# Routing weights of the last four expert pairs by way of HBM, silu in place in its bank

**Profiler page.** How to read it: one execution, slowest core, us unless ns; L and a number is a source line. 1 busy time by engine, 2 the same in 40 slices (tenths; PEclk the granted TensorE clock), 3 DMA queues, 4 the chain that set the end, 5 groups by cost and what they waited for, 6 DMA issues and landing times.

```text
span 46.9 us, 754 instructions; the slowest of 8 cores (46.1 to 46.9 us)
## 1 busy us (share of the span) xinstructions
PE 40.5 (86%) x232; PEld 30.4 (65%) x232; DVE 31.7 (67%) x120; ACT 22.8 (49%) x45; POOL 27.4 (58%) x36
## 2 busy tenths in 40 slices
PE   0999907799998979996999999999999999999500
PEld 0333304479954667493999878868898889899300
DVE  2206798659349999999716999899960975386300
ACT  0075088644307999403306849549712949233200
POOL 4950649201999072092490039999999999990000
PEclk9999999999999999999999999999999999999999
DMA  0489999975000000000000000000000000000060
GB/s 0 93 255 146 235 298 236 304 284 213 11 0 0 0 0 0 7 0 0 14 0 0 0 0 0 0 0 0 0 0 0 0 0 0 14 0 0 0 216 7
DMA packets 1667, 2.74 MB, mean 58 GB/s; under 512 B 336, under 2 KB 1248, under 8 KB 1664
## 3 DMA queue, kind: packets, MB, share of 16 engines
q1 hardware_dynamic: 1056, 2.29, 17.7%
q10 hardware_dynamic: 608, 0.40, 2.8%
HBM read 2.44 MB, written 0.26 MB: 57 GB/s over the span
## 4 chain that ended last, share of the span: by engine, by line
PE 60%; DVE 20%; DMA 7%; ACT 3%; issue 3%; POOL 2%; POOLq 0%
PE bank L764 9%; PE bank L760 9%; PE bank L761 8%; DMA xin<-x 7%; PE bank L670 5%; PE bank L833 4%; PE bank L807 4%; PE bank L829 4%; PE bank L830 4%; PE bank L676 4%; DVE bn L378 3%; DVE xf L524 3%; DVE att L507 2%; DVE gw_diag L467 2%; PE bank L665 2%
## 5 line engine op out<-in xcount | busy, mean ns | idle before, releaser
L654 PE MATMUL bank<-warm 128*128 128x512 bf16 x32 | 9.8, 440 | 1.1 <-DVE warm L372 1.1
L366 POOL TENSOR_TENSOR h_lo<-hfull,h_hi 128x512 fp32r<-128x512 f32 x7 | 8.8, 1296 | 0.1
L760 PE MATMUL bank<-xft_hi,gu_hi 128*128 128x512 f32 (+1 forms) x20 | 7.4, 373 | 0.0
L761 PE MATMUL bank<-xft_hi,gu_lo 128*128 128x512 f32 (+1 forms) x20 | 7.1, 361 | 0.0
L334 POOL TENSOR_TENSOR gu_lo<-gu,gu_hi 128x256 fp32r<-128x256 f32 (+1 forms) x9 | 6.1, 697 | 1.5 <-ACT gu_hi L259 1.4
L764 PE MATMUL bank<-xft_lo,gu_hi 128*128 128x512 f32 (+1 forms) x20 | 7.0, 365 | 0.0
L654 PEld LDWEIGHTS bank<-warm 128*128 128x128 bf16 x32 | 3.5, 115 | 4.6 <-issue 2.2
L272 ACT ACTIVATE silu<-bank 128x512 f32<-128x512 f32 x8 | 4.8, 595 | 3.1 <-PE bank L764 3.0
L577 DVE TENSOR_TENSOR hfull<-prod,bank 128x512 f32<-128x512 f32 x7 | 4.7, 682 | 2.2 <-PE bank L807 2.2
L276 ACT CAST h_hi<-hfull 128x512 fp32r<-128x512 f32 x7 | 4.2, 618 | 2.0 <-DVE hfull L577 1.9
L572 DVE TENSOR_TENSOR prod<-silu,bank 128x512 f32<-128x512 f32 x7 | 4.8, 685 | 0.1
(11 more groups left out here) (123 smaller groups left out, 81.5 us busy)
## 6 DMA issues: line engine op xcount, KB each, us to landing
gu<-gate_up SPq DMA_DIRECT2D x1, 576.0 KB, 8.3
dn<-down_w SPq DMA_DIRECT2D x1, 576.0 KB, 9.3
gu<-gate_up SPq DMA_DIRECT2D x1, 512.0 KB, 7.2
xin<-x ACTq DMA_DIRECT2D x2, 128.0 KB, 4.1
xin<-x SPq DMA_DIRECT2D x2, 128.0 KB, 4.0
select_f<-pair_select SPq DMA_DIRECT2D x1, 128.0 KB, 9.2
out_t<-result_t ACTq DMA_DIRECT2D x1, 128.0 KB, 2.0
out_t<-result_t SPq DMA_DIRECT2D x1, 128.0 KB, 2.0
```

Source lines behind the costliest of these rows:

```text
L366: nc.gpsimd.tensor_tensor(h_lo[c][:], hfull[c][:], word(h_hi[c][:]), ALU.subtract).then_inc(s["h_lo_pool"], 1)
L654: mm(bank[free][:], warm[:], warm[:].unsqueeze(1).broadcast_to([P, TILES, P]), start=True, stop=True)
L760: mm(out_[:, tokens], gu_hi[:, cols], xft_hi[:, tokens], start=True, stop=False)
L761: mm(out_[:, tokens], gu_lo[:, cols], xft_hi[:, tokens], start=False, stop=False)
```

**Starting point.**

| | before |
|---|---|
| median of three runs | 48.77 us |
| profiled execution | 48.74 us |
| its span | 46.9 us (slowest of eight cores, 46.1 to 46.9) |
| PE busy | 40.5 us (86%), 232 matmuls |
| DVE busy | 31.7 us (67%) |
| ACT busy | 22.8 us (49%) |
| POOL busy | 27.4 us (58%) |
| granted TensorE clock | 1.0 (mean, core shown) |

**Reference program.**

```python
# x: 4 x 1024 x 128; E, H, K = 16, 64, 8
logits = _l2norm(xf) @ _l2norm(gate_w).T
scores = sigmoid(logits)
topk_scores, topk_idx = top_k(scores, K)
topk_w = topk_scores / sum(topk_scores)
combine = sum(one_hot(topk_idx, E) * topk_w[..., None], axis=1)   # token x expert
g = einsum('nd,edh->neh', xf, w_gate)
u = einsum('nd,edh->neh', xf, w_up)
y = einsum('neh,ehd->ned', silu(g) * u, w_down)
routed = einsum('ned,ne->nd', y, combine)
shared = silu(xf @ sw_gate) * (xf @ sw_up) @ sw_down
out = x + routed + shared
```

**Patch.** For pairs 4 to 7 the select matmul is gone. VectorE writes the routing weights a third time, into columns 32 to 47 of `comb_hl`, so that the transposes leave them as rows 32 to 47 of the routing bank. ScalarE copies these 16 rows to SBUF, ahead of its copy `comb_t`. SyncE writes them to HBM (32 KB) and reads, for each of the four pairs, two rows back, each repeated over 64 partitions (256 KB a pair). For these pairs VectorE multiplies up by the weights first (`weighted_up`), then by the silu (`closed`), which ScalarE has written over the gate in its own PSUM bank. Gate 6 goes to bank 4 and gate 7 to bank 1.

```diff
--- before.py
+++ after.py
@@ -16,6 +16,9 @@
 SHARED = PAIRS
 CHUNKS = PAIRS + 1
 LAST = PAIRS - 1
+SELECTED = 4
+H_ORDER = {0: 1, 1: 2, 2: 3, 3: 4, 4: 5, 5: 6, 6: 7}
+ROWS = 2 * E
 REPEAT = OWN // (2 * TILES)
 CHUNK_W = 2 * P
 GU = PAIRS * CHUNK_W + 2 * H
@@ -134,9 +137,11 @@
         comb = sb("comb", [P, TILES, E])
         comb_hl = sb("comb_hl", [P, TILES, P], f32r)
         comb_t = sb("comb_t", [P, OWN], f32r)
-
-
-        silu = [sb(f"silu{c}", [P, OWN]) for c in range(CHUNKS)]
+        comb_rows = sb("comb_rows", [P, OWN])
+        comb_b = {c: sb(f"comb_b{c}", [P, OWN]) for c in range(SELECTED, PAIRS)}
+
+
+        silu = [sb(f"silu{c}", [P, OWN]) if c < SELECTED or c == SHARED else None for c in range(CHUNKS)]
         prod = [sb(f"prod{c}", [P, OWN]) for c in range(PAIRS)]
         hfull = [sb(f"hfull{c}", [P, OWN]) for c in range(CHUNKS)]
         h_hi = [sb(f"h_hi{c}", [P, OWN], f32r) for c in range(PAIRS)]
@@ -156,7 +161,7 @@
 
         ps_y = [bank[0], bank[2]]
         ps_shared = bank[4]
-        ps_gate = [bank[1], bank[6]]
+        ps_gate = [bank[1], bank[6], bank[1], bank[6], bank[1], bank[6], bank[4], bank[1]]
         ps_up = [bank[7], bank[3]]
         ps_route = bank[5]
         ps_comb = bank[4:6]
@@ -169,11 +174,14 @@
             stats2_dve stats2_joint stats2_set rstd2_set norm2_dve norm2_set half_inv_set xf_set xft_ps xft_hi_set xft_lo_set
             gw_dve gw_n2_set gw_inv_set gw_diag_set gwt_ps gwt_dve gwt_set select_set
             gu_hi_set gu_lo_set dn_hi_set dn_lo_set select_zero comb_zero
-            logit_ps half_dve half_logit_set tanh_set route_dve comb_set comb_ps comb_t_set
+            logit_ps half_dve half_logit_set tanh_set route_dve comb_set comb_ps comb_t_set comb_rows_set rows_out
             gate_ready up_ready silu_set prod_set comb_ready hfull_set shared_ps silu_shared_set shared_set shared_hi_set h_hi_set
             h_lo_pool h_lo_last shared_lo_set y_ready result_act result_dve stored""".split()
         s = {n: ctx.enter_context(nc.semaphore(n)) for n in names}
+        spread_in = {c: ctx.enter_context(nc.semaphore(f"spread_in{c}")) for c in range(SELECTED, PAIRS)}
         x_loaded = [ctx.enter_context(nc.semaphore(f"x_loaded{k}")) for k in range(PIECES)]
+
+        rows_dram = nc.dram_tensor("rows_dram", (E, OWN), f32, kind="Internal").ap()
 
         block = ctx.enter_context(nc.Block())
 
@@ -204,6 +212,12 @@
             sp.dma_start(dn[:], down_w).then_inc(s["dn_in"], 16)
             sp.wait_ge(s["select_zero"], 1)
             sp.dma_start(select_f[0:2 * E, :], pair_select).then_inc(s["select_in"], 16)
+            sp.wait_ge(s["comb_rows_set"], 1)
+            sp.dma_start(rows_dram[:, :], comb_rows[ROWS:ROWS + E, :]).then_inc(s["rows_out"], 16)
+            sp.wait_ge(s["rows_out"], 16)
+            for c in range(SELECTED, PAIRS):
+                sp.dma_start(comb_b[c][:], rows_dram[2 * c:2 * c + 2, :].unsqueeze(1).broadcast_to([2, H, OWN])
+                             ).then_inc(spread_in[c], 16)
             sp.wait_ge(s["result_dve"], 1)
             sp.dma_start(out[:, piece(1)], result_t[:, piece(1)]).then_inc(s["stored"], 16)
             sp.wait_ge(s["stored"], 32)
@@ -269,10 +283,11 @@
 
             def silu_of(c):
                 act.wait_ge(s["gate_ready"], c + 1)
-                nc.scalar.activation(silu[c][:], ps_gate[c % 2][:], ACT.Silu).then_inc(s["silu_set"], 1)
+                to = silu[c] if c < SELECTED else ps_gate[c]
+                nc.scalar.activation(to[:], ps_gate[c][:], ACT.Silu).then_inc(s["silu_set"], 1)
 
             def high_of(c):
-                act.wait_ge(s["hfull_set"], c + 1)
+                act.wait_ge(s["hfull_set"], H_ORDER[c])
                 nc.scalar.copy(h_hi[c][:], hfull[c][:]).then_inc(s["h_hi_set"], 1)
 
             act.wait_ge(s["half_logit_set"], 1)
@@ -284,6 +299,7 @@
             silu_of(2)
             silu_of(3)
             act.wait_ge(s["comb_ps"], 1)
+            nc.scalar.copy(comb_rows[ROWS:ROWS + E, :], ps_route[ROWS:ROWS + E, :]).then_inc(s["comb_rows_set"], 1)
             nc.scalar.copy(comb_t[:], ps_route[:]).then_inc(s["comb_t_set"], 1)
             act.wait_ge(s["shared_set"], 1)
             nc.scalar.copy(h_shared[0:H, :], hfull[SHARED][0:H, :]).then_inc(s["shared_hi_set"], 1)
@@ -577,6 +593,16 @@
                 nc.vector.tensor_tensor(hfull[c][:], prod[c][:], ps_comb[c % 2][:], ALU.mult).then_inc(s["hfull_set"], 1)
 
 
+            def weighted_up(c):
+                dve.wait_ge(s["up_ready"], c + 1)
+                dve.wait_ge(spread_in[c], 16)
+                nc.vector.tensor_tensor(prod[c][:], comb_b[c][:], ps_up[c % 2][:], ALU.mult).then_inc(s["prod_set"], 1)
+
+            def closed(c):
+                dve.wait_ge(s["prod_set"], c + 1)
+                dve.wait_ge(s["silu_set"], c + 1)
+                nc.vector.tensor_tensor(hfull[c][:], prod[c][:], ps_gate[c][:], ALU.mult).then_inc(s["hfull_set"], 1)
+
             def shared_product():
                 dve.wait_ge(s["silu_shared_set"], 1)
                 nc.vector.tensor_tensor(hfull[SHARED][0:H, :], silu[SHARED][0:H, :], ps_shared[H:P, :],
@@ -613,6 +639,7 @@
             scale = inv_best[:].unsqueeze(2).broadcast_to([P, TILES, E])
             nc.vector.tensor_tensor(comb_hl[:, :, 0:E], chosen[:], scale, ALU.mult)
             nc.vector.tensor_tensor(comb[:], chosen[:], scale, ALU.mult).then_inc(s["route_dve"], 1)
+            nc.vector.tensor_tensor(word(comb_hl[:, :, ROWS:ROWS + E]), chosen[:], scale, ALU.mult)
             dve.wait_ge(s["route_dve"], 6)
             nc.vector.tensor_tensor(comb_hl[:, :, E:2 * E], comb[:], word(comb_hl[:, :, 0:E]),
                                     ALU.subtract).then_inc(s["comb_set"], 1)
@@ -622,20 +649,19 @@
             product(2)
             share(0)
             share(1)
-            for c in range(3, LAST):
-                product(c)
-                share(c - 1)
-            share(LAST - 1)
-
+            product(3)
+            share(2)
+            share(3)
+            for c in range(4, LAST):
+                weighted_up(c)
+                closed(c)
+
+            weighted_up(LAST)
+            dve.wait_ge(s["prod_set"], PAIRS)
             dve.wait_ge(s["silu_set"], PAIRS)
-            dve.wait_ge(s["comb_ready"], PAIRS)
-            nc.vector.tensor_tensor(prod[LAST][:], silu[LAST][:], ps_comb[LAST % 2][:],
-                                    ALU.mult).then_inc(s["prod_set"], 1)
-            dve.wait_ge(s["up_ready"], PAIRS)
-            dve.wait_ge(s["prod_set"], PAIRS)
             for p in range(2):
                 nc.vector.tensor_tensor(hfull[LAST][:, piece(p)], prod[LAST][:, piece(p)],
-                                        ps_up[LAST % 2][:, piece(p)], ALU.mult).then_inc(s["hfull_set"], 1)
+                                        ps_gate[LAST][:, piece(p)], ALU.mult).then_inc(s["hfull_set"], 1)
             for p in range(2):
                 dve.wait_ge(s["h_hi_set"], PAIRS + p)
                 nc.vector.tensor_tensor(h_lo[LAST][:, piece(p)], hfull[LAST][:, piece(p)],
@@ -788,9 +814,11 @@
             def gate_of(c):
 
                 pe.wait_ge(s["gu_lo_set"], c + 1 if c < 5 else c + 2)
-                if c >= 2:
+                if 2 <= c < 6:
                     pe.wait_ge(s["silu_set"], c - 1)
-                split_product(ps_gate[c % 2][:], c * CHUNK_W).then_inc(s["gate_ready"], 1)
+                elif c >= 6:
+                    pe.wait_ge(s["hfull_set"], {6: 3, 7: 5}[c])
+                split_product(ps_gate[c][:], c * CHUNK_W).then_inc(s["gate_ready"], 1)
 
             def up_of(c):
                 if c >= 2:
@@ -871,15 +899,11 @@
             down_of(SHARED)
             down_of(0)
             gate_of(6)
-            select_of(4)
             up_of(6)
-            select_of(5)
             down_of(1)
             gate_of(7)
-            select_of(6)
             down_of(2)
             down_of(3)
-            select_of(7)
             up_of(7)
             down_of(4)
             down_of(5)
```

**Effect.** Slower: a run takes 31.6% more time than it did.

The changed kernel takes 64.05 us (median; 63.72 to 64.59) against 48.77 us, a ratio of 1.316 with the 95% interval 1.309 to 1.323. The profiled execution spans 62.3 us instead of 46.9 us.

A forecast was written before the change was run, and what follows sets the result against it. TensorE was taken to bound the kernel where the change acts; of some 0.8 us it comes earlier, 0.5 us becomes waiting for GpSimd and about 0.3 us is gained: 48.77 - 0.3 = about 48.5 us, range 48.0 to 49.3 us.

The forecast's parts named there:

- the price of the transfer: Read-back from HBM: first 256 KB estimated at 2.5 us after a store of 2.0 us; pair 4's weights arrive about 34.3 us.
- the limit of 35.3 us: Before up_of(6), which needs VectorE's product and would start about 36.1 us: pair 4's weights are in time until about 35.3 us.
- The way to the other side: HBM round trip lands 2 us later, same rows read 64 times over; up_of(6), gate_of(7) stall; about 49.8 us; over 2% slower: 0.10.
- What was forecast of GpSimd: At pair 6's low pass: TensorE some 0.8 us earlier, about 0.3 us gained, 0.5 us turned into waiting for GpSimd's h_lo.
- the added ScalarE copy: Ahead of comb_t, about 0.57 us long; select 0 had about 0.5 us to spare, so TensorE loses 0.1 to 0.2 us.
- GpSimd's delay: GpSimd's queue of seven h_lo starts from routing weights that come 0.1 us later because of VectorE's extra write.
- from that low part to the end of the pass that reads it: Pair 6's h_lo ready at 42.4 us, 0.2 us to the matmul, so its low pass starts at about 42.6 us.
- the removed matmuls: Four select matmuls of pairs 4 to 7, 0.23 us each on TensorE's chain, 0.92 us in all, are taken out.
- the write to HBM: Routing weights stored to HBM before the read-back: a store was taken to land after 2.0 us.
- the two products behind the last up: After up_of(7) VectorE has two products instead of one, but up_of(7) ends 0.8 us earlier, so the last pair isn't later.

**Why the prediction was wrong.**

The prediction was 48.5 us (48.0 to 49.3), with 0.10 for a slowdown over 2%. It was 64.05 us.

**The main cause of the slowdown is the shape of the read-back: a transfer whose outermost size is 2 ran on about 2 of the core's 16 DMA engines.** While it ran, the DMA share was 0.13 and the rate 52 GB/s, so each pair's 256 KB took 5.1 us, and the last of the four landed at 55.7 us, where in the kernel before the last pair's first product started at 40.6. With the same rows read by transfers of outermost size 64, the rate rose to 141 to 202 GB/s and the kernel took 1.003 times its time before (0.997 to 1.008) in the four shortest of ten executions, and 49.64 against 48.83 us in the median of all. With the outermost size of 2 kept and 128 different rows read, it took 63.7 us. With 256 KB a transfer kept and 128 as the outermost size (other data, loaded early), the rate was 375 GB/s at a share of 0.98. By the Trainium skill, DMA: Bandwidth & Descriptors, the section "Why a DMA increments its semaphore by 16 and not by 1", such a DMA uses the largest number of engines up to 16 that divides the slowest dimension larger than 1 of both access patterns. By that rule this one gets 2, and the measured 0.13 of 16 agrees, as do the packets: two at a time in 86 to 90% of the time.

**The step that failed** is the price of the transfer. The prediction took 2.5 us for the first 256 KB, from a 128 KB store of 2.0 us and half of a 512 KB load of 7.2 us, and had the weights of pair 4 arrive at 34.3 us (its own terms, 29.5 + 2.0 + 2.5, give 34.0). Both of those transfers had 128 partitions as their outermost size; this one had 2. Pair 4 arrived at 40.3 us, 9.1 us after its issue, and pairs 5 to 7, which the sum passed over as harmless, 5.1 us apart behind it. A rate read from one transfer was carried to another of the same size in bytes and another shape.

**Even the right shape was dearer than predicted.** Read by halves with 64 as the outermost size, a transfer of 128 KB took 3.5 us from issue to landing (median), where the sum had 2.5 us for all 256 KB. On one core of the profiled execution pair 4's weights arrived at 36.6 us, later than the 35.3 us up to which the prediction had them harmless; TensorE waited 1.3 us there and the span was 47.8 us. On the seven others the product started between 34.4 and 35.4 us, or at 35.8 us on one that had its routing weights 0.8 us late, and the stretch from these to the result was as long as before, 16.7 to 16.8 us. That fits the limit of 35.3 us; it is the landing that is late on one core of eight.

**The way to the other side was named with the wrong cause and size.** It blamed the 64-fold reading of the same rows, with 2 us lost and 49.8 us in all. The kernel that reads 128 different rows in each transfer was as slow, 63.7 us, which refutes that reason.

**What was forecast of GpSimd held in kind and not in size.** The prediction said that of some 0.8 us that TensorE comes earlier, 0.5 us turns into waiting for GpSimd's low parts and 0.3 us is gained. With the round trip left out (the buffers filled early with other data) and all else of the change kept, TensorE came 0.7 us earlier, as the added ScalarE copy cost the first select 0.3 us and not 0.1 to 0.2, and its weight load waited 0.6 us; but the kernel took 0.999 times its time before (0.996 to 1.003). Two terms were too small by 0.1 us each. GpSimd's delay was put at 0.1 us, for VectorE's extra write; that write delayed it by 0.02 us, but the same copy also holds up h_shared, the high part of the shared expert, on which GpSimd waits 0.32 us, and the seventh low part came 0.2 us later. And from that low part to the end of the pass that reads it the prediction had 0.2 us and a pass of 0.12; it took 0.43 us. In the kernel before, the low part was ready only 0.27 us before the weight load of its pass started, at 42.32 and 42.59 us. With that subtraction moved to VectorE as well, the kernel was 0.3 us faster than before (ratio 0.994, 0.991 to 0.997). So the removed matmuls are worth time only once GpSimd is relieved.

**What held:** the write to HBM was cheap (1.59 us), the new order of the PSUM banks and the two products behind the last up cost nothing that can be measured (the kernel without the round trip ran at 0.999, and with GpSimd relieved at 0.994).

**What to carry to other kernels.**

Before pricing a transfer by its bytes, read the outermost size of both its access patterns: a repeat written as 2 x 64 x 512 ran at 52 GB/s, and as two of 64 x 512 at 141 to 202. A late landing on one of eight cores is enough to lengthen the device time. A low DMA share beside a long wait for a DMA, here 0.13, can mean that few engines carry it: the bandwidth to spare was out of this transfer's reach. And when matmuls are taken from a chain of TensorE, look at how early the engine that feeds its last passes is done: here 0.3 us of spare time in GpSimd was all that 0.92 us of removed passes could have won.

**What the runs showed of the hardware that wasn't expected.**

**TensorE's clock.** In the kernel before its mean was 0.99 to 1.00 on every core. In the changed kernel it stayed at 1.00 while TensorE stood idle from 37 to 41 us, was 0.66 on average from 41 to 46 us, when TensorE worked again, and 1.00 from 46 to 51 us (the windows above). From 51 to 56 us, with three matmuls, it was 0.54:

```profile
51.00:56.00 5.00, 1.38 (x3) 0.79 (x3) 1.27 (x3) 0.62 (x1) 1.27 (x1) 0.54 0.11 44
```

At the end of the span it was at its lower level, 1.2 GHz (0.50 from 56 to 60.5 us). The last three passes of 256 columns there take 0.21 to 0.23 us each of the chain, against 0.12 before:

```profile
59.08 0.21 PE bank L857
59.29 0.21 PE bank L858
59.51 0.23 PE bank L861
```

That is 9 passes of the last pairs, some 0.8 us (9 x 0.09). It is no more than a small part of the loss: from the last pair's first product to the end of the span the changed kernel is only 0.2 us longer than the kernel before. It goes with the waits for the weights: the kernel that waited as long for other rows had a mean clock of 0.87 to 0.89, and the three whose buffers were filled in time or by halves 0.98 to 1.00.

**Issuing.** Four transfers of outermost size 2 kept SyncE's queue busy for 10.74 us, the third alone 4.44 us and the fourth 5.0 us, while the eight with 64 took 4.86 us together. So issuing itself was held up while earlier transfers of this shape were unfinished. Pair 4's weights took 9.1 us from the first issue, more than the 5.1 us of each later pair, and from 31 to 37 us the rate was only 23 GB/s; why the start is slower isn't settled.

**VectorE beside GpSimd.** With two inputs in SBUF, VectorE's subtraction of 512 columns took 1.06 us, more than twice the 0.42 us of one of 256 columns alone, and the GpSimd subtraction that ran beside it took 1.75 us instead of 1.3. The Trainium skill, SBUF — State Buffer, the section "SBUF: two separate sides", says that when such a VectorE instruction and a GpSimd one meet, the one that starts first holds the ports they share for its whole length and the other waits. That one of GpSimd's was longer beside VectorE's agrees; no run here shows the lock itself.
